# Token mixing of a pair of batches: full 128x128 matmuls against a block-diagonal P in place of 64x64 ones

**Profile.** One profiled execution on the slowest core, in us unless ns is written; L12 is line 12 of the kernel. 1 busy time (PEld: TensorE's weight loads), 2 busy tenths in 40 slices (PEclk: granted clock), 3 DMA queues, 4 the chain that ended last, 5 costly groups with the idle time before them and its releaser, 6 DMA issues.

```text
span 186.0 us, 6474 instructions
## 1 busy us (share of the span) xinstructions
PE 173.1 (93%) x2368; PEld 132.1 (71%) x2368; DVE 84.9 (46%) x201; ACT 59.4 (32%) x116; POOL 90.7 (49%) x195
## 2 busy tenths in 40 slices
PE   6569989979699999999999999999999999999991
PEld 6448848557577868768786887878688777868570
DVE  4067566645885707434560743356054432505101
ACT  2063564231613234118023411702250270324101
POOL 2222858403457428727752873785298162517000
PEclk9958999999999999999999999999999999999999
DMA  4699911100370308724940973394087339107233
GB/s 99 213 373 366 284 43 63 42 9 0 95 248 26 125 5 237 256 103 153 259 179 0 245 241 107 108 326 157 0 231 249 114 73 336 42 4 237 107 113 113
DMA packets 16546, 27.83 MB, mean 150 GB/s; under 512 B 4370, under 2 KB 4370, under 8 KB 16530
## 3 DMA queue, kind: packets, MB, share of 16 engines
q1 hardware_dynamic: 13648, 22.32, 36.0%
q0 software_dynamic: 2304, 5.25, 10.7%
q10 hardware_dynamic: 578, 0.07, 0.2%
HBM read 18.85 MB, written 8.78 MB: 149 GB/s over the span
## 4 chain that ended last, share of the span: by engine, by line
PE 89%; DMA 4%; DVE 2%; issue 1%; ACT 1%; SPq 1%; POOL 0%; DVEq 0%
PE o_ps L727 62%; PE y_ps L727 13%; PE z_ps L727 7%; PE p_ps L727 4%; DMA w_sb<-in_L_cond_W_dram 4%; PE y_ps L739 1%; SPq L232 1%; DVE g L550 1%; PE y_ps L776 1%; DVE u0T L550 0%; DVE wb L555 0%; DVE o_sb L711 0%; PE y_ps L764 0%; ACT g L386 0%; ACT u0T L386 0%
## 5 line engine op out<-in xcount | busy, mean ns | idle before, releaser
L727 PE MATMUL o_ps<-g,yy 128*128 128x512 f32 x384 | 92.4, 395 | 0.0
L727 PEld LDWEIGHTS o_ps<-g,yy 128*128 128x128 f32 x384 | 70.7, 188 | 15.8 <-issue 0.4
L628 DVE COPY y_all<-y_ps 128x512 f32<-128x512 f32 x32 | 20.6, 686 | 53.3 <-PE y_ps L727 53.2
L332 POOL COPY u_sel<-u_tab 128x64 f32 x128 | 33.8, 302 | 20.3 <-issue 13.0
L313 POOL DMA_INDIRECT w_all<-in_L_cond_weights_dram,w_rows x32 | 31.9, 996 | 11.2 <-issue 7.8
L322 POOL DMA_INDIRECT v_sel<-v_table,v_rows x16 | 15.4, 960 | 35.8 <-PE o_ps L727 32.9
L455 ACT ACTIVATE o_sb<-o_ps 128x512 f32<-128x512 f32 x30 | 15.7, 602 | 39.1 <-PE o_ps L727 39.1
L436 ACT ACTIVATE yy<-y_all 128x512 fp32r<-128x512 f32 x32 | 19.5, 632 | 15.2 <-DVE y_all L628 15.1
L635 DVE TENSOR_TENSOR yy<-y_all,yy 128x512 fp32r<-128x512 f32 x32 | 21.5, 713 | 4.3 <-ACT yy L436 4.0
L727 PE MATMUL y_ps<-p_now,x_raw 64*64 64x64 f32 x1024 | 19.6, 222 | 0.0
L727 PEld LDWEIGHTS y_ps<-p_now,x_raw 64*64 64x64 f32 x1024 | 17.4, 134 | 1.7 <-issue 0.4
(11 more groups left out here) (121 smaller groups left out, 122.4 us busy)
## 6 DMA issues: line engine op xcount, KB each, us to landing
x_raw<-in_x_dram SPq DMA_DIRECT2D x16, 512.0 KB, 5.5
out_dram<-o_sb SPq DMA_DIRECT2D x14, 512.0 KB, 4.0
w_sb<-in_L_cond_W_dram SPq DMA_DIRECT2D x4, 256.0 KB, 5.6
wb_sb<-in_L_cond_W_base_dram SPq DMA_DIRECT2D x4, 256.0 KB, 7.5
wp_sb<-in_L_cond_Wp_dram SPq DMA_DIRECT2D x2, 512.0 KB, 8.3
wt_sb<-in_L_cond_Wt_dram SPq DMA_DIRECT2D x1, 1024.0 KB, 9.8
out_dram<-o_sb SPq DMA_DIRECT2D x4, 256.0 KB, 2.2
w_all<-in_L_cond_weights_dram,w_rows POOLq DMA_INDIRECT x32, 3.1
```

The lines of the kernel that those rows point to most:

```text
L332: nc.gpsimd.tensor_copy(u_sel[u % 2][:, :, b, RANK * part:RANK * part + RANK], u_tab[:, :, bass.ds(e, 1), :].rearrange("p k a r -> p k (a r)")
L628: nc.vector.tensor_copy(y_all[u % 2][:, :, :].rearrange("p k (b t) -> p b k t", b=2), y_of(u)).then_inc(yf_set, 1)
L727: return nc.tensor.matmul(dst, lhsT, rhs, start=start, stop=stop)
```

**Starting point.**

| | us |
|---|---|
| median of 3 runs | 189.06 (187.62 to 189.59) |
| profiled execution, its own time | 187.77 |
| its span | 186.0 |
| TensorE busy in the span | 173.1 (93%) |
| VectorE / ScalarE / GpSimd busy | 84.9 / 59.4 / 90.7 |
| mean granted TensorE clock | 0.982 of full |

**Task.**

```python
x = x + L0(x)    # x W_base^T + scaled low-rank term, adapter itok_B_0_3 of 4, rank 16
x = x + L1(x)    # x W^T + scaled low-rank term, adapter itok_B_0_6 of 8, rank 16
# L2 and L3 mix the 64 tokens of a batch: w is 64x64
x = x + jnp.einsum('bct,bcd->bdt', x, L2_weights[itok_B_0_7])
x = x + jnp.einsum('bct,bcd->bdt', x, L3_weights[itok_B_1_198])
```

**Modification.** P is stored as a 128x128 block-diagonal matrix per pair: GpSimd sets the whole tile to zero once, and ScalarE copies the two 64x64 blocks in with two copies in place of one. A pair's y is then four matmuls with the whole 128 partitions of x as the stationary operand and 128 columns of P as the moving one, where it was sixteen with 64x64 blocks. The result of a pair now lies in one bank of y_ps, in the order that y_all has, and the copy out of PSUM needs no rearrangement. The counts of the semaphore p_set are doubled.

```diff
-        p_now = sb("p_now", [PART, QUAD, SEQ])
+        p_now = sb("p_now", [PART, QUAD, PART])
...
-            return y_ps[:, :, D // 2 * (u % 2):D // 2 * (u % 2) + D // 2].rearrange("p b (k t) -> p b k t", k=KC)
+            return y_ps[:, u % 2, :].rearrange("p (k t) -> p k t", k=KC)
...
+            nc.gpsimd.memset(p_now[:, :, :], 0.0).then_inc(zero_set, 1)
...
-                nc.scalar.activation(p_now[:, :, :], p_ps[:, 0:QUAD * SEQ].rearrange("p (n d) -> p n d", d=SEQ),
-                                     ACT.Copy).then_inc(p_set, 1)
+                for b in range(2):
+                    rows = slice(SEQ * b, SEQ * b + SEQ)
+                    nc.scalar.activation(p_now[rows, :, SEQ * b:SEQ * b + SEQ],
+                                         p_ps[rows, 0:QUAD * SEQ].rearrange("p (n d) -> p n d", d=SEQ),
+                                         ACT.Copy).then_inc(p_set, 1)
...
-                nc.vector.tensor_copy(y_all[u % 2][:, :, :].rearrange("p k (b t) -> p b k t", b=2),
-                                      y_of(u)).then_inc(yf_set, 1)
+                nc.vector.tensor_copy(y_all[u % 2][:, :, :], y_of(u)).then_inc(yf_set, 1)
...
                 for u in range(2 * h, 2 * h + 2):
                     for k in range(KC):
-                        for half in range(2):
-                            to = slice(SEQ * half, SEQ * half + SEQ)
-                            col = D // 2 * (u % 2) + SEQ * k
-                            d = PART * k + SEQ * half
-                            for b in range(2):
-                                rows = slice(SEQ * b, SEQ * b + SEQ)
-                                last = mm(y_ps[to, b, col:col + SEQ], x_raw[rows, u, d:d + SEQ], p_now[rows, u, :],
-                                          True, True)
+                        cols = slice(PART * k, PART * k + PART)
+                        last = mm(y_ps[:, u % 2, cols], x_raw[:, u, cols], p_now[:, u, :], True, True)
                     last.then_inc(y_done, 1)
```

More of the change, by code:

```diff
@@ L148, in build @@
         ident2_set = sem("ident2_set")
+        zero_set = sem("zero_set")
         ids_in, e3_in = sem("ids_in"), sem("e3_in")
@@ L470, in _ @@
                  bank_of("u0")[:, 0:KC * R0].rearrange("p (k r) -> p k r", k=KC))
+            act.wait_ge(zero_set, 1)
             copy_p(0)
@@ L836, in token_ready @@
                 pe.wait_ge(w3_plus, i + 1)
-                wait(pe, p_set, i)
+                wait(pe, p_set, 2 * i)
             def token_mix(i):
@@ L850, in mix_ready @@
                 pe.wait_ge(x_in[h], 16 * (i + 1))
-                pe.wait_ge(p_set, i + 1)
+                pe.wait_ge(p_set, 2 * (i + 1))
             def mix(h):
```

**Effect.** Slower: a run takes 5.8% more time than it did.

| | before | after |
|---|---|---|
| median of 10 runs, us | 188.94 (187.62 to 189.59) | 199.75 (199.02 to 200.34) |
| ratio | | 1.0579 [1.0551, 1.0606] |
| profiled execution, its own time / span, us | 187.77 / 186.0 | 200.3 / 198.6 |
| TensorE busy, us | 173.1 | 186.1 |
| TensorE records | 2368 | 1600 |

What follows compares the result with a forecast made beforehand. The prediction took TensorE to bound the kernel: 16 y halves on the path, each 1.0 us longer at 2.1 us, made +16 us likeliest, with side work adding and saving nothing, so 204.5 us, range 198 to 208.

Steps and rivals of the forecast that it cites:

- What bounds the kernel: Wherever the change acts: TensorE, busy 1.09 of 1.09 us in the y stretch; a microsecond of y is one of span.
- The count of records and of columns: In a y half: 64 records before, 16 after, each with twice the columns.
- the price of a record: Full-array y record: about 110 ns for 128 columns plus about 24 ns, some 131 ns, or 2.1 us a half.
- low end: Full-array y records no quicker than 107 ns: 1.7 us a half, 0.6 more, +10 us in all.
- Half the array's work on zeros: In the y matmuls after: the same multiply work fills the array, but half of it falls on zeros; no separate size.
- The side work that was expected to cost nothing: Second P copy and simpler y copy on ScalarE and VectorE have microseconds of slack; memset runs before weights arrive.
- The strongest way to the other side: y stretch limited by 17 ns a record; full-array record 53 ns, half 0.85 us, kernel 185 us; faster by over 1%: 0.04.

**Why the prediction was right, and which term was too large.**

**The main cause.** The sixteen 64x64 matmuls of a pair ran on four quarters of TensorE's array side by side; the four 128x128 ones use the whole array one at a time, with twice the moving columns in each record. By the traces, a round of four quarter-array records started every 59 ns before, and a full-array record starts every 112 ns after. A half (two pairs) has 16 rounds or 16 full records. With what it takes to start and to leave the quarters (16 rounds alone would be 0.94 us), it went from 1.09 to 1.81 us. With sixteen halves that is 11.5 us, all on TensorE, which is never idle in these stretches; the kernel measured 10.8 us slower (188.94 to 199.75). With the 64x64 matmuls put back and everything else of the change kept, it took 189.14 us, against 188.26 for the kernel before in the same batch.

**What bounds the kernel: right.** TensorE is busy in every us of the y stretches before and after, at full granted clock, and the longer y appears almost one for one in the distance from half to half: over the last fifteen y halves y took 11.5 us more, and the distance from the first to the last z group grew by 11.1.

**The count of records and of columns: right, the price of a record: too high.** The prediction put a full-array record at some 131 ns, about 110 for its 128 columns and 24 more taken over from the fp32r matmuls with 512 moving columns. It comes every 112 ns: the columns' price was right, and the 24 ns do not belong there. That made 2.1 us a half and +16 us likeliest (204.5 us) where 1.81 us and +10.8 us were measured; with 112 ns the same sum gives 1.79 us a half and +11.2 us. The result lies in the predicted range of 198 to 208 us, but near its low end. That end came from setup matmuls with 128x128 weights at 107 ns a record (+0.6 us a half, +10 us). It was the better estimate, and for a reason that the prediction did not have: see the next point.

**Half the array's work on zeros: true, but half the story.** Kernels that leave out a part of y show it. Full-array matmuls with only 64 of the moving columns (half the streamed zeros gone) still came every 112 ns, and zero-free matmuls with 64 rows and 128-column weights, which leave nothing out, took 1.93 us a half, more than the change itself. Full-array matmuls with 128 moving columns and weights of 64 columns came every 109 ns. Only with both at 64 columns, three quarters of y left out, did a record come every 58 ns, and that kernel took 189.43 us. So a record is held by its moving columns or by the width of its stationary operand, whichever is longer, and here both are about 110 ns. The Trainium skill, "TensorE: Matmul & The Clock Gate", section "LDWEIGHTS (loading the stationary operand)", gives a weight load as its columns divided by 1.2, in ns, whatever the number of rows: 107 ns for 128 columns and 53 for 64, as an estimate by that page. The 112 and 58 ns from record to record agree with it within 6 ns, and so does the run with half the rows, which was no faster for them. The weight-load records themselves last longer than the page's figure, 192 ns with 128 columns and 138 with 64, but they too differ by 54 ns for the 64 columns.

**The side work that was expected to cost nothing: nearly so.** With the 64x64 matmuls back, the second P copy, the memset and the wider P left the ratio at 1.004 [0.9999, 1.0081]: between nothing and 1.5 us, not settled. The memset did not make the first y late (48.02 us in that kernel's trace, 48.21 in before's).

**The strongest way to the other side: refuted.** It was that before was limited by 17 ns a record and not by the array. Reordering before's own 64x64 matmuls, so that those of one quarter follow each other, raised the y half to 2.61 us and the kernel by 24.0 us to 211.79, with the same records. The 17 ns a record came of four quarters at work at once, 59 ns a round, and of the start and end of a half. The Trainium skill, "TensorEngine Tiling (Array Packing)", section "Key Properties", says that different tiles can load weights and multiply in parallel; the starts 7 ns apart within each round before agree.

**What to carry to other kernels.**

Where the profile shows records of small matmuls coming much closer together than one record lasts, the array is already shared among tiles; count rounds over the tiles, not instructions, before merging them. Fewer, larger matmuls padded with zeros did not pay here: a record's spacing went by the longer of moving columns and stationary columns, both doubled, and taking either one back alone gained nothing. Among tiles, issue round-robin: here the order alone was worth 24 us of 188.

**What the runs showed of the hardware.**

- An f32 record of 128 moving columns or with a 128-column stationary operand came every 109 to 112 ns, one with both at 64 every 58 ns, all at full clock; with a 128-column stationary operand of 64 rows in place of 128 it was 112 ns all the same.
- A change of how matmuls divide the array has a price. From the start of the last y record to that of the first o record (128x128) it was 148 ns before, and 31 ns in the changed kernel, whose y and o use the array alike. But in the six halves in which the 64x64 P matmuls follow y, it was 16 to 21 ns before and 205 ns after. Over the nine halves of the one kind and the six of the other the two about cancel.
- With the matmuls of one quarter in a row, records came every 41 ns on average, against 58 to 59 ns for the first few of one quarter; the records of neighbouring quarters seem to overlap in part.
- The granted clock fell to half (1.2 GHz) in two of the six runs, in the first half, 1.5 to 2 us after a pause of 1.4 us in which TensorE had stood idle for the first y to be copied. The same pause, of 1.4 to 1.6 us, stands in all eight traces, and in six of them the clock stayed at full behind it; what makes the difference is open. The half clock cost 1.6 and 3.3 us, which is why the halves, not only the totals, have to be compared.
